# Spreading the per-tile products of a graph layer's adjacency build over four group borders

## The diff under test

TensorE does the key product at the fourth group's border, the value product of the tile before at the first group's, and signals the two with semaphores of their own. VectorE does the two elu steps of the tile before at the borders of the next tile's first and second groups, ScalarE the copy of the values and the exponential at the first group's. ScalarE's loop still holds two tiles, now with the first tile in front of it; VectorE's loop holds one tile, with the first tile in front. What is computed is the same.

```diff
--- before.py
+++ after.py
@@ -274,7 +274,7 @@
         g_T = sem("g_T"); g_row = sem("g_row"); g_col = sem("g_col"); nss_ready = sem("nss_ready")
         hi_ready = sem("hi_ready"); lo_ready = sem("lo_ready"); p_vo = sem("p_vo")
         r_hs = sem("r_hs"); r_hsT = sem("r_hsT"); r_hT = sem("r_hT"); r_row = sem("r_row")
-        m_row = sem("m_row"); m_T = sem("m_T"); m_xT = sem("m_xT"); m_P = sem("m_P"); m_min = sem("m_min")
+        m_row = sem("m_row"); m_T = sem("m_T"); m_xT = sem("m_xT"); m_P = sem("m_P"); m_V = sem("m_V"); m_min = sem("m_min")
         m_exp = sem("m_exp"); m_v = sem("m_v"); m_f = sem("m_f"); m_KV = sem("m_KV"); kv_ready = sem("kv_ready")
         n_t = sem("n_t"); n_mv = sem("n_mv"); n_sd = sem("n_sd"); n_x1 = sem("n_x1"); n_T = sem("n_T")
         n_x1T = sem("n_x1T"); n_h = sem("n_h"); n_g = sem("n_g"); n_y = sem("n_y")
@@ -611,13 +611,17 @@
                 mm_.then_inc(h_p, 1)
 
 
-            def keys_values(t):
+            def keys(t):
                 pe.wait_ge(m_f, t + 1)
+                for c_ in range(HALVES):
+                    mm_ = pe.matmul(psA[:, 0:D], hrowT[:, c_ * P:(c_ + 1) * P], wqkvT[:, c_, D:2 * D], start=(c_ == 0), stop=(c_ == HALVES - 1))
+                mm_.then_inc(m_P, 1)
+
+            def values(t):
                 pe.wait_ge(m_v, t + 1)
-                for ps, o in ((psA, D), (psB, 2 * D)):
-                    for c_ in range(HALVES):
-                        mm_ = pe.matmul(ps[:, 0:D], hrowT[:, c_ * P:(c_ + 1) * P], wqkvT[:, c_, o:o + D], start=(c_ == 0), stop=(c_ == HALVES - 1))
-                mm_.then_inc(m_P, 1)
+                for c_ in range(HALVES):
+                    mm_ = pe.matmul(psB[:, 0:D], hrowT[:, c_ * P:(c_ + 1) * P], wqkvT[:, c_, 2 * D:3 * D], start=(c_ == 0), stop=(c_ == HALVES - 1))
+                mm_.then_inc(m_V, 1)
 
             def key_value_sums(t, rows_=P):
                 pe.wait_ge(m_f, t + 2)
@@ -691,13 +695,16 @@
                     (_, (lo, hi)) = nc.values_load_multi_w_load_instructions(
                         words[0:1, bass.ds(t * GPT + g, 1), 0:2], engines=[mybir.EngineType.PE], min_val=0, max_val=NG * NS,
                         skip_runtime_bounds_check_because="made on the chip from counts, clamped there")
+                    if g == 0 and not first:
+                        values(t - 1)
                     if g == 1:
                         turn(t)
                         if not first:
                             key_value_sums(t - 1)
                     if g == 2:
                         project(0, t)
-                        keys_values(t)
+                    if g == 3:
+                        keys(t)
                     pe_lo = pe.alloc_register(f"pe_lo{nc.next_id()}")
                     pe.reg_alu(pe_lo, lo, 0, ALU.max)
                     lo = pe.snap(pe_lo, donate=True, min_val=0, max_val=NG * NS)
@@ -718,6 +725,7 @@
             build(0, True)
             with pe.Fori(1, NT) as t:
                 build(t)
+            values(NT - 1)
             key_value_sums(NT - 1, LAST)
             pe.matmul(psKV, zeros[:, 0:P], zeros[:, 0:HALVES * (P + 1)], start=False, stop=True).then_inc(m_KV, 1)
 
@@ -897,22 +905,24 @@
             act.wait_ge(cum_ready, 1)
             act.wait_ge(xn_ready, NT)
 
-            def build(t, s, before_):
+            def features(t):
+                act.wait_ge(m_V, t + 1)
+                act.wait_ge(m_KV, t + 1)
+                act.activation(vaug[:, :, 0:P], psB[:, 0:D].rearrange("p (c n) -> p c n", c=HALVES), ACT.Copy).then_inc(m_v, 1)
+                act.wait_ge(m_min, t + 1)
+                act.activation(mexp[:, :], melu[:, :], ACT.Exp).then_inc(m_exp, 1)
+
+            def build(t, s, before_, first=False):
                 act.wait_ge(h_T, t + 1)
                 act.activation(hrow[:, :], nodes[:, bass.ds(t, 1), :], ACT.Copy).then_inc(h_ready, 1)
                 act.wait_ge(a_out[s], 16 * (before_ + 1))
                 for g in range(GPT):
+                    if g == 0 and not first:
+                        features(t - 1)
                     if g == 1:
                         copy_turned(t)
                     if g == 2:
                         copy_product(t, t)
-
-                        act.wait_ge(m_P, t + 1)
-                        act.wait_ge(m_KV, t + 1)
-                        act.activation(vaug[:, :, 0:P], psB[:, 0:D].rearrange("p (c n) -> p c n", c=HALVES), ACT.Copy).then_inc(m_v, 1)
-                    if g == 3:
-                        act.wait_ge(m_min, t + 1)
-                        act.activation(mexp[:, :], melu[:, :], ACT.Exp).then_inc(m_exp, 1)
                     for b in range(WB * PW):
                         d0 = (g * WB * PW + b) * 8
                         act.wait_ge(win_ready[b], t * GPT + g + 1)
@@ -922,7 +932,11 @@
                 for b in range(WB * PW):
                     act.wait_ge(win_free[b], t * GPT + GPT + 1)
                 act.sem_inc(a_ready, 1)
-            by_two(act, build)
+            build(0, 0, 0, True)
+            with act.Fori(0, NT // 2) as i:
+                build(2 * i + 1, 1, i)
+                build(2 * i + 2, 0, i + 1)
+            features(NT - 1)
 
 
             def queries(t):
@@ -1156,10 +1170,13 @@
                                          op0=ALU.max, op1=ALU.add).then_inc(m_f, 1)
 
 
-            def build(t, s, before_):
+            def build(t, s, before_, first=False):
                 for g in range(GPT):
-                    if g == GPT - 1:
-                        elu_min(psA, t)
+                    if g == 0 and not first:
+                        elu_min(psA, t - 1)
+                    if g == 1 and not first:
+                        dve.wait_ge(m_KV, t)
+                        elu_sum(psA, t - 1)
                     (_, (lo, hi, *start)) = nc.values_load_multi_w_load_instructions(
                         words[0:1, bass.ds(t * GPT + g, 1), :], engines=[mybir.EngineType.DVE], min_val=0, max_val=NG * NS,
                         skip_runtime_bounds_check_because="made on the chip from counts, clamped there")
@@ -1178,10 +1195,13 @@
                                 dve.tensor_scalar(onehot_w[:, u, k, :], iota_w,
                                                   w_base[:, bass.ds(t * WPT + g * WB + u, 1)], key[:, bass.ds(q_ + k, 1)],
                                                   ALU.add, ALU.is_equal).then_inc(oh_ready[u][k], 1)
-                dve.wait_ge(m_KV, t + 1)
-                elu_sum(psA, t)
                 largest(t, t)
-            by_two(dve, build)
+            build(0, 0, 0, True)
+            with dve.Fori(1, NT) as t:
+                build(t, 0, 0)
+            elu_min(psA, NT - 1)
+            dve.wait_ge(m_KV, NT)
+            elu_sum(psA, NT - 1)
 
             dve.wait_ge(deg_sd, 1)
             total = dve.value_load(words[0:1, NG - 1, 1:2], min_val=NG, max_val=NG * NS)
```

## The program it belongs to

```python
def gnn(features, W0, b0, W1, b1, W2, b2, src, dst):      # three times:
    h = h * norm_src[:, None] @ W
    agg = segment_sum(h[src], dst, num_segments=N)
    h = relu(agg * norm_dst[:, None] + b)                 # no relu the third time

def mix(x, Wqkv, ...):
    q, k, v = split(x @ Wqkv.T, 3)                        # 8 heads of 32
    q = elu(q) + 1; k = elu(k) + 1
    kv = einsum('shd,shm->hmd', k, v); ksum = k.sum(over s)
    t = einsum('lhd,hmd,lh->lhm', q, kv, 1 / (q . ksum + 1e-6))
    ...                                                   # two layer norms and an MLP

xn = layernorm(x)
x = x + gnn(xn, ..., src, dst) + mix(xn, ...)
x = x + ffn(layernorm(x))                                 # 8 experts, top 2
```

## Baseline

| | |
|---|---|
| time, median of 3 runs | 4980.21 us (4970.73 to 4987.05) |
| the profiled execution | 4977.19 us, span 4975.6 us |
| granted TensorE clock, mean over the span | 0.881 of full |
| busy over the span: TensorE, VectorE, ScalarE | 84%, 51%, 22% |
| one-hot products of the build (L712), first and last start | 288.2 us, 1957.1 us |

### One profiled run, no edit

The page is one execution under the profiler, slowest core; times in us unless marked ns, Lnnn a source line. Parts: engine busy times, 40 slices in busy tenths (PEclk is TensorE's granted clock), DMA queues, the critical chain, the costliest instruction groups (busy, mean ns, idle before and its releaser), DMA issues. The chain is left out here.

```text
span 4975.6 us, 91283 instructions
## 1 busy us (share of the span) xinstructions
PE 4174.5 (84%) x27769; PEld 3092.0 (62%) x27770; DVE 2517.9 (51%) x8274; ACT 1099.3 (22%) x2360; POOL 554.3 (11%) x641
## 2 busy tenths in 40 slices
PE   4967877777777776999989999599999805999997
PEld 3923333333333333888868888499999704888886
DVE  7999887887887767111131111255555632111111
ACT  1001122222222334000020000233333301333332
POOL 1000000000000000000000000023223353222221
PEclk7588887888788877999989999799999957999998
DMA  7000011101111112333323333233333332322223
GB/s 201 0 0 25 28 52 52 52 39 52 52 49 56 52 65 91 130 142 129 142 98 137 136 135 139 90 112 113 125 112 116 118 122 59 69 54 53 53 53 79
DMA packets 135404, 420.62 MB, mean 85 GB/s; under 512 B 24373, under 2 KB 82060, under 8 KB 128730
## 3 DMA queue, kind: packets, MB, share of 16 engines
q1 hardware_dynamic: 107658, 367.41, 20.9%
q0 software_dynamic: 26816, 51.08, 4.6%
q10 hardware_dynamic: 784, 0.79, 0.1%
HBM read 292.13 MB, written 133.51 MB: 86 GB/s over the span
## 5 line engine op out<-in xcount | busy, mean ns | idle before, releaser
L752 PE MATMUL bank<-xbuf,abuf 128*128 128x256 f16 (+1 forms) x7203 | 1619.8, 274 | 19.6 <-DMA abuf<-adj 11.0
L754 PE MATMUL bank<-xbuf,abuf 128*128 128x256 f16 x7203 | 1614.9, 273 | 0.1
L712 PE MATMUL bank<-xbuf 128*128 128x392 f16 x3264 | 993.0, 401 | 192.0 <-DVE xbuf L1178 185.5
L1178 DVE TENSOR_SCALAR xbuf<-xbuf 128x392 f16<-128x392 f16 x3264 | 1109.8, 387 | 3.3 <-issue 1.0
L712 PEld LDWEIGHTS bank<-xbuf 128*128 128x128 f16 x3264 | 327.2, 104 | 810.0 <-DVE xbuf L1178 733.6
L752 PEld LDWEIGHTS bank<-xbuf,abuf 128*128 128x128 f16 x7203 | 700.2, 97 | 143.9 <-ACT xbuf L954 19.8
L754 PEld LDWEIGHTS bank<-xbuf,abuf 128*128 128x128 f16 x7203 | 699.4, 97 | 104.0 <-issue 1.0
L1175 DVE TENSOR_TENSOR xbuf<-xbuf 128x256 f16<-128x256 f16 x1632 | 483.1, 296 | 292.8 <-issue 214.6
L919 ACT ACTIVATE abuf<-bank 128x392 f16<-128x392 f32 x784 | 326.4, 502 | 1145.8 <-PE bank L716 1145.8
L825 PE MATMUL bank<-abuf,xbuf 128*128 x1696 | 429.4, 381 | 11.4 <-issue 10.0
L832 PE MATMUL bank<-xbuf,abuf 128*128 128x256 f32 x1696 | 433.7, 383 | 0.0
(11 more groups left out here) (266 smaller groups left out, 3445.2 us busy)
## 6 DMA issues: line engine op xcount, KB each, us to landing
abuf<-adj SPq DMA_DIRECT2D x147, 800.0 KB, 5.9
abuf<-adj SPq DMA_DIRECT2D x147, 768.0 KB, 4.5
adj<-abuf SPq DMA_DIRECT2D x49, 1568.0 KB, 5.2
xbuf<-in_L_ffn_W_dram POOLq DMA_DIRECT2D x16, 1024.0 KB, 7.6
routed<-blank SPq DMA_DIRECT2D x1, 14706.0 KB, 51.8
abuf<-routed SPq DMA_DIRECT2D x54, 258.0 KB, 2.7
out_dram<-sums SPq DMA_DIRECT2D x1, 6250.0 KB, 22.0
nodes<-in_x_dram SPq DMA_DIRECT2D x1, 6144.0 KB
```

The costliest lines, as they stand in the source:

```text
L712: mm_ = pe.matmul(windows[u * PW + b][:, 0:HB], onehot_lo[:, u, :, k], onehot_w[:, u, k, b * HB:(b + 1) * HB], start=False, stop=False)
L752: return pe.matmul(acc[s][:, 0:wide_], a16[:, s, h, :], x_hi[:, h, 0:wide_], start=(h == 0), stop=(h == NT - 1))
L754: return pe.matmul(acc[s][:, 0:D], a16[:, s, h, :], x_lo[:, h, :], start=False, stop=False)
L1178: dve.tensor_scalar(onehot_w[:, u, k, :], iota_w, w_base[:, bass.ds(t * WPT + g * WB + u, 1)], key[:, bass.ds(q_ + k, 1)], ALU.add, ALU.is ...
```

## Forecast, written ahead of the run

The prediction took VectorE to set the build's pace, with TensorE waiting for it. Gains of 77 us (waits) and 78 us (loop return) sum to 155 us, 140 counted: 4840 us, range 4780 to 5005.

## Measured

New time over old: 0.968, so faster.

The changed kernel takes 4820.77 us (median; 4820.02 to 4823.1) against 4980.44 us before: ratio 0.968, 95% interval 0.9665 to 0.9695, about 160 us less. All of it lies in the build.

The account below looks back on a forecast made before the run.

Parts of the forecast that it names:

- the wait at the third group: Adjacency build, third group: TensorE's twelve products make VectorE stop 1.75 us; moving keys and values returns nearly all of 77 us.
- the loop's return: Return of VectorE's two-tile build loop: 4.26 us of idle, read as the body being fetched again; about 78 us net gain.
- one tile's code stays, two tiles' does not: VectorE's build loop: the two-tile body is fetched again each turn; if the one-tile code stays resident, 102 us goes.
- 102 us of fetching less 24 us for twice as many returns: VectorE's loop return: 24 x 4.26 us of fetching goes, 48 returns cost 24 us, about 78 us net.
- The charge of 0.5 us for a return: VectorE's one-tile loop: each of 48 returns was taken to cost some 0.5 us, 24 us in all.
- the 2.26 us at the second tile's first border: VectorE's idle at the second tile's first group border, counted with the issue time at group and tile borders: 2.26 us.
- some borders stay exposed: Group borders in the build: some keep their idle time, so 140 us of the 155 us sum was counted.
- The strongest other side: VectorE's loop: one-tile body still fetched at each return, +102 us against -77 us, about 5005 us; slower given 0.18.

## Looking back

### Why the prediction was right, and where its reasons were not

The forecast was 4840 us, in a range of 4780 to 5005, with two gains: about 77 us of VectorE's waiting for TensorE, and about 78 us of idle time at the return of VectorE's loop. The kernel took 4820.77 us instead of 4980.44.

**The cause of the outcome.** VectorE sets the pace of the build, and two kinds of its idle time went. About 85 to 96 of the 160 us come from the loop's code, which is no longer fetched again at each return: with the one-tile loop put into the old kernel alone it took 4893.33 us (85 us less), and with the old two-tile loop only moved by 126 instructions it took 4888.49 us (96 us less); in both the instruction packets fell from 128 to 11 and 14, and the issue time of VectorE (idle time for which the profile shows no wait) from 212.5 us to 127.6 and 117.1 us. The other 70 us or so come from the spreading of TensorE's products, with the elu steps moved along with them: from the old kernel with the one-tile loop (4893.33 us) to the whole change (4820.77 us) it is 73 us. In VectorE's idle time between these two kernels, 52 us are its wait for TensorE (77.4 to 25.5 us), 12 us a wait of the first elu step for TensorE, and 13 us issue time; some 3 us of a new wait of the second elu step for ScalarE go off that. No run moved the products without the elu steps.

**Right: the wait at the third group.** TensorE did twelve products there in a row, and VectorE stopped for 1.75 us with its four buffers full. With keys and values elsewhere the key product and the value product take 1.12 us each at borders of their own. The size was off by a third: the forecast took back nearly all of the 77.3 us, and 25.5 us stayed. Of these 26 waits, 18 with 19.4 us come right behind the four project products of the third group, in just the 18 tiles where TensorE's granted clock had fallen to 0.50, its lower level (1.2 GHz), so that these products took 1.5 to 2.05 us instead of 1.10 us. The products (L610) in one of them, where the granted clock was 0.50 from 742.1 to 745.3 us, the wait behind them, and the products in the next tile:

```profile
742.08 2.04 PE L610 MATMUL bank<-wg,hrowT 128*128 128x256 f32 x4 [0.70 <-issue]
...
745.28 0.29 DVE L1192 TENSOR_TENSOR xbuf<-xbuf 128x256 f16<-128x256 f16 x1 [1.28 <-PE bank L719]
...
771.89 1.10 PE L610 MATMUL bank<-wg,hrowT 128*128 128x256 f32 x4 [0.70 <-issue]
```

At the full clock the project products alone no longer make VectorE wait. When the store of the finished block was released later, they ran slow in 6 tiles instead of 18, the granted clock in the build was 0.97 instead of 0.93, and 5.1 us of the wait were left. TensorE also stands idle for less time at the second group's border then; that this is why its clock falls less often is not shown. The first elu step's wait for TensorE, 9.0 us before, went as well and was not in the sum.

**Right in kind, wrong in reason: the loop's return.** The idle time of 4.26 us at the return was fetching, as 128 instruction packets for 24 turns had suggested: it went together with the packets, and before, three packets of that turn started at 1517.1, 1517.5 and 1520.6 us, around the gap of 1518.1 to 1522.4 us. The forecast tied it to size: one tile's code stays, two tiles' does not. A run with spread products and a two-tile loop shows that step to be wrong: 13 packets and 4820.09 us, as fast as the one-tile loop. A two-tile loop was fetched again only where it began 164 instructions into VectorE's list, as counted in the program; at 290 and at 420 it stayed. The change had done two things to the loop, made it shorter and set it behind the first tile. The shorter loop alone is enough, and so is the place alone, as the old loop moved to 290 shows. The Trainium skill, on its page Runtime: NRT & Kernel Launch, section Instruction fetch mechanics, says that a taken branch to code outside the window of two blocks of 256 instructions waits for a fetch. The trace agrees that a return can cost such a fetch: the 23 returns of the old loop had 109.7 us of idle time. Which places keep a loop resident the runs do not settle: the loops at 164 and 420 lie 256 apart and behaved differently, but their bodies differ in where the elu steps stand.

**The size of that term: near by luck.** The forecast was 102 us of fetching less 24 us for twice as many returns, 78 us; 85 us were measured with the one-tile loop and 96 us with the moved one. The charge of 0.5 us for a return came from no row, and the runs show none: added up from the timelines, VectorE's idle time at the starts of tiles fell from 110.2 us to 0.9 us with the one-tile loop, which returns at each tile, and to 0.7 us with the moved one. That is more than the 102 us. What was lost again came at another place: the idle time at the borders to the second groups rose from 56.8 us to 81.9 us with the one-tile loop and to 72.2 us with the moved one. So the deduction had the right size for a cost that is not there.

**Not seen: the store.** The forecast read the 2.26 us at the second tile's first border (from its first to its second group) as one more border cost. In the changed kernel 13 tiles have a gap of 3.2 to 4.1 us there. They are the 13 tiles whose first group holds only 8 one-hot products, so that VectorE comes to this border while the store of the tile before is still under way; each of these gaps begins inside that store and ends 0.7 to 0.9 us after its last packet. Where the first group holds 16 or more, the store is over by then or nearly so, and the gap is 1.6 us at most and mostly about 0.9 us. In the same 13 tiles the kernel before had 25.7 us of idle time at this border and the changed kernel 46.6 us, so about 21 us of what the faster returns won was given back. With the store released in the next tile's second group no gap is over 2.1 us, and the kernel takes 4773.55 us, 47 us less. The forecast had only "some borders stay exposed", 15 us, for all of this. That it is the load of the group's bounds into registers which is slow beside the store is inferred from its place in the program; what the runs show is that the gap goes with the store.

**The strongest other side.** A body that is fetched at every return, with twice the returns, would have made about 5005 us. It did not happen: the one-tile loop was fetched again at neither of the two places where it stood (11 and 12 packets). The chance for it was real: for the two-tile loop it hung on where the loop happened to stand, and no row of the trace before could tell that.

### What to carry to other kernels

Idle time called "issue" at a loop's return, with instruction packets that come in step with the loop, was code being fetched here; before such a loop is rewritten, move it by some hundred instructions and count the packets, since adding 126 small instructions was worth 96 us. When two parts of a change overlap in what they remove, test each alone: here the one-tile loop was worth 85 us, everything but the one-tile loop 158 us, and both together 160 us. After an engine's idle border is closed, look at which transfer now lies under the next border: releasing a store later gave another 47 us. And when a sum comes out near, check its terms one by one: here a charge for returns that cost nothing stood in for idle time that came back at another border.

### What the runs showed of the hardware that was not expected

- The same VectorE loop of about 274 instructions was fetched again at nearly every return at one place in the code (128 packets, 1.05 MB) and not 126 instructions further on (14 packets, 0.11 MB). Its 23 returns had idle times of 3.5 to 5.6 us at the first place and next to none at the second (0.7 us in all).
- While a store of 1568 KB from SBUF was under way, the border between two groups, at which VectorE and TensorE load the group's bounds, took VectorE 3.2 to 4.1 us of idle time instead of about 0.9 us, and TensorE 1.4 to 1.9 us instead of 0.7 us.
- TensorE's granted clock in the build rose from 0.82 to 0.93, and to 0.97 with the store released later, for the same products, while TensorE's idle time there fell from 379 to 307 and 296 us. Although VectorE sets the pace, the clock reaches it: in the kernel before, seven waits in the third group took 3.3 to 3.5 us where the granted clock had fallen to 0.50 during TensorE's products there, and the others at most 1.8 us. How much of the gain is the clock's was not measured by itself.
